# Attention on one core: masked query copy on VectorE, x normalised first, a new order of the fill, ten dummy products

**Profile.** The page is one execution under the profiler, slowest core; times in us unless marked ns, Lnnn a source line. Parts: engine busy times, 40 slices in busy tenths (PEclk is TensorE's granted clock), DMA queues, the critical chain, the costliest instruction groups (busy, mean ns, idle before and its releaser), DMA issues. The chain is left out here.

```text
span 522.4 us, 8884 instructions
## 1 busy us (share of the span) xinstructions
PE 428.9 (82%) x2712; PEld 248.4 (48%) x2712; DVE 304.3 (58%) x819; ACT 252.3 (48%) x560; POOL 203.4 (39%) x375
## 2 busy tenths in 40 slices
PE   5989998799689975964976988759999799986965
PEld 4634444455344434534964644525555534444433
DVE  5046664457736656479745488884235546645864
ACT  3137775543366661475304544234333356663577
POOL 3284542218355425007032367541437264542100
PEclk9559999989989999887997999875999979997997
DMA  7810000000000000000000000000000000000001
GB/s 187 211 55 1 0 1 1 1 0 1 0 2 3 0 1 0 1 1 0 1 1 0 2 1 0 1 2 0 0 2 0 2 0 1 0 3 2 0 1 40
DMA packets 16629, 6.87 MB, mean 13 GB/s; under 512 B 7866, under 2 KB 16464, under 8 KB 16592
## 3 DMA queue, kind: packets, MB, share of 16 engines
q1 hardware_dynamic: 16592, 6.41, 4.7%
HBM read 5.88 MB, written 0.52 MB: 12 GB/s over the span
## 5 line engine op out<-in xcount | busy, mean ns | idle before, releaser
L1485 DVE TENSOR_REDUCE q_tok_max<-bank_nat 128x8 f32<-128x1024 f32 x48 | 56.5, 1218 | 21.4 <-PE bank_nat L1782 21.4
L726 ACT ACTIVATE arena<-bank_skq 128x1024 f32<-128x1024 f32 x48 | 49.2, 1024 | 38.7 <-PE bank_skq L1805 38.7
L1805 PE MATMUL bank_skq<-arena 64*128 64x512 f32 x192 | 59.3, 696 | 3.3 <-DVE arena L1498 2.0
L550 POOL TENSOR_TENSOR arena<-arena 128x512 f32<-128x512 f32 x24 | 32.2, 1345 | 52.7 <-DVE arena L1611 31.6
L809 ACT ACTIVATE arena<-bank_nat 128x512 f32<-128x512 f32 x28 | 16.7, 598 | 50.8 <-PE bank_nat L1937 50.8
L1611 DVE TENSOR_TENSOR arena<-arena,bank_nat 128x512 f32<-128x512 f32 x24 | 16.3, 687 | 39.6 <-ACT arena L809 33.0
L1936 PE MATMUL bank_nat<-xn_group_feat,w_gate 128*128 128x512 f32 x56 | 33.2, 678 | 0.0
L509 POOL COPY v_placed<-v_tok 128x64 f32<-128x64 f32 (+1 forms) x48 | 9.9, 242 | 59.2 <-PE bank L1818 55.5
L1937 PE MATMUL bank_nat<-xn_group_feat,w_up 128*128 128x512 f32 x56 | 32.0, 655 | 0.0
L1507 DVE RECIPROCAL rden<-bank 128x16 f32<-128x16 f32 x24 | 6.2, 258 | 41.8 <-PE bank L1827 41.8
L1782 PE MATMUL bank_nat<-arena,q_feat 32*128 32x512 f32 x192 | 29.9, 686 | 0.0
(11 more groups left out here) (352 smaller groups left out, 1006.1 us busy)
## 6 DMA issues: line engine op xcount, KB each, us to landing
x_res<-in_x_dram SPq DMA_DIRECT2D x2, 256.0 KB, 3.0
ctx_tok<-in_ctx_dram SPq DMA_DIRECT2D x1, 512.0 KB, 5.3
t_nat<-in_L_ffn_w_dram SPq DMA_DIRECT2D x2, 256.0 KB
w_gate<-in_L_ffn_Wg_dram SPq DMA_DIRECT2D x1, 512.0 KB, 4.1
w_up<-in_L_ffn_Wu_dram SPq DMA_DIRECT2D x1, 512.0 KB, 4.9
w_down<-in_L_ffn_Wd_dram SPq DMA_DIRECT2D x1, 512.0 KB, 4.1
w_gate<-in_L_ffn_w_gate_dram SPq DMA_DIRECT2D x1, 256.0 KB, 3.3
w_up<-in_L_ffn_w_up_dram SPq DMA_DIRECT2D x1, 256.0 KB, 3.6
```

The costliest lines, as they stand in the source:

```text
L550: g.tensor_tensor(H[:, Q % 2, :], HU[:, r % 2, :], WB[:, r % 2, :], ALU.mult).then_inc(S["h_ready"], 1)
L726: s.activation(flat(PTs[:, k, r]), SKQ[:, :], ACT.Exp, scale=ATT_SCALE).then_inc(S["exp_done"], 1)
L1485: last = v.tensor_reduce(top, sc, AX.X, ALU.max)
L1805: mm(B[4 + i][:, :], KL[rows, k, r], QZ[rows, r].rearrange("p j q -> p (j q)"), start=True, stop=True).then_inc(S["skq_done"], 1)
```

**Starting point.**

| | us |
|---|---|
| median of 3 runs (519.52 to 527.35) | 521.89 |
| the profiled execution's own time | 524.17 |
| span in its trace | 522.4 |
| TensorE busy (PE) | 428.9, 82% |
| VectorE busy (DVE) | 304.3, 58% |
| ScalarE busy (ACT) | 252.3, 48% |
| GpSimd busy (POOL) | 203.4, 39% |

**Task.**

```python
x = x + _L0_xattn_ref(_layernorm(x), ctx, ctx, ...)   # biases bq, bk, bv, bo
x = x + _L0_ffn_ref(_layernorm(x), ...)               # mixture of 8 experts
x = x + _L1_xattn_ref(_layernorm(x), ctx, ctx, ...)   # no biases
x = x + _L1_ffn_ref(_layernorm(x), ...)               # quantised
x = x + _L2_xattn_ref(_layernorm(x), ctx, ctx, ...)   # recurrent
x = x + _L2_ffn_ref(_layernorm(x), ...)               # mixture of 16 experts
x = x + _L3_xattn_ref(_layernorm(x), ctx, ...)        # bias bo
x = x + _L3_ffn_ref(_layernorm(x), ...)               # ternary, convolution

# the attention of layer 0; those of 1 and 3 are the same with fewer biases
Q = (query @ Wq.T + bq).reshape(B, S, H, Hd).transpose(0, 2, 1, 3)
K = (key @ Wk.T + bk).reshape(B, S, H, Hd).transpose(0, 2, 1, 3)
V = (value @ Wv.T + bv).reshape(B, S, H, Hd).transpose(0, 2, 1, 3)
attn = softmax(Q @ K^T / sqrt(Hd))
out = (attn @ V).transpose(0, 2, 1, 3).reshape(B, S, D) @ Wo.T + bo
```

**Modification.** The odd half of the masked copy moves from ScalarE to VectorE: two operations in the first attention, one of twice the size in the others. `norm_x` comes ahead of the copy; TensorE transposes x (`xt`) ahead of the first `shifted` and turns back ahead of the second; ScalarE copies the transposed x ahead of its first `exp`. In the first attention, x and the context are loaded in two halves each, the context's second half and its keys are made ready after the first scores, and the values after the first tile's two `shifted`; the value bias is multiplied into the output bias (`ob_done`) and no longer added to the values. The experts' constants move on GpSimd from the fill to behind the loop and, for the second expert stage, to the later constants. In the second and third attention the statistics of the last four tiles move behind the second `row_max`, and ten dummy products are issued in the first tile. Cut to its core:

```diff
         def job_bank(j):

-            return [MK, MY, OB, MX][j % 4] if j < 7 else QB[j % 4]
+            return [OB, MK, OB, MK, MY, MY, MY][j] if j < 7 else QB[j % 4]
...
+            def tokens(t):
+                sp.dma_start(X[:, 4 * t:4 * t + 4, :], A["x"][4 * t:4 * t + 4].rearrange("b t d -> t b d")).then_inc(dma[f"x{t}"], 16)
+
+            def context(t):
+                sp.dma_start(CTX[:, 4 * t:4 * t + 4, :], A["ctx_1024"][4 * t:4 * t + 4].rearrange("b t d -> t b d")).then_inc(
+                    dma[f"ctx{t}"], 16)
+
+            tokens(0)
+            context(0)
             for j, n in enumerate("q k v o".split()):
                 sp.dma_start(WN[:, 0, j, :], A[f"L0_xattn_W{n}"]).then_inc(dma["att0"], 16)
-            for j, n in enumerate("q k".split()):
+            for j, n in enumerate("q k v".split()):
                 sp.dma_start(bqk[:, j:j + 1], A[f"L0_xattn_b{n}"].rearrange("(p a) -> p a", a=1)).then_inc(dma["b0"], 16)
-            sp.dma_start(brow[:, :], A["L0_xattn_bv"].rearrange("(a n) -> a n", a=1)).then_inc(dma["b0"], 16)
+            tokens(1)
+            context(1)
...
                         keys_by_side(a, T, 1)
+                        if a == 0 and T.first:
+                            values(a, T)
                         values(a, T, 1)
                     if a != 1:
                         output_bias(a, T)
-                    if a == 0 and T.first:
-                        moe_constants()
                     if T.has(-2):
                         rstd_of(ATT[a] + 1, T, -2)
+                    if a > 0 and T.first:
+                        rstd_group(ATT[a], 1)
                 if a == 0:
                     pool.wait_ge(dve_const, 4)
-                    pool.wait_ge(su_evac, 4)
+                    pool.wait_ge(su_evac, 3)
                     keys_by_head(a, Tile(0, first=True))
                     keys_by_side(a, Tile(0, first=True))
                     keys_by_head(a, Tile(0, first=True), 1)
-                    values(a, Tile(0, first=True))
-                    pool.wait_ge(dma["b0"], 5 * 16)
                 tiles(pool, body, steps, 6, lead=2)
+                if a == 0:
+                    moe_constants(moes[0])
...
-                def q_odd(T):
-
-                    n = NT * a + T.t
-                    act.wait_ge(S["qz_even"], C + n + 1)
-                    act.wait_ge(S["skq_done"], C + 4 * n)
-                    for j in range(4):
-                        if a == 0:
-                            last = s.activation(QZ[:, 1, j, :], MX[:, P:2 * P], ACT.Identity, scale=blk[:, 1, j:j + 1], bias=bq_odd[:, j:j + 1])
-                        else:
-                            last = s.activation(QZ[:, 1, j, :], MX[:, P:2 * P], ACT.Copy, scale=blk[:, 1, j:j + 1])
-                    last.then_inc(S["qz_odd"], 1)
-
                 def exp(T, r):

                     n, k = NT * a + T.t, T.k
...
                 def body(T):
                     if T.has(-2):
                         ot(T, -2)
-                    q_odd(T)
-                    exp(T, 0)
                     if T.has(2):
                         xt(T, 2)
+                    exp(T, 0)
+                    if a == 0 and T.first:
+                        evac(flat(VT[:, 0, 0:4]))
                     if T.has(-1):
                         oraw(T, -1)
                     if T.has(2):
                         q(T, 2)
                         q_tok(T, 2)
                     exp(T, 1)
+                    if a == 0 and T.first:
+                        evac(flat(VT[:, 0, 4:8]))
...
                 def run():
                     s.activation(warm[:, 1:2], warm[:, 0:1], ACT.Exp)
+                    xt(Tile(0), 1)
                     if a == 0:
-                        evac(flat(VT[:, 0, 4:8]))
-                    xt(Tile(0), 1)
+                        evac(CT[:, 512:1024])
                     q(Tile(0), 1)
                     q_tok(Tile(0), 1)
+                    if a == 0:
+                        evac(flat(KT[:, 0, 4:8]), bias=bqk[:, 1:2])
...
-                def q_even(T):
+                def q_blocks(T):

                     n = NT * a + T.t
                     dve.wait_ge(S["qx_done"], C + n + 1)
-                    dve.wait_ge(S["skq_done"], C + 4 * n - 2)
-                    qx = MX[:, 0:P].unsqueeze(1).to_broadcast([P, 4, P])
-                    heads = blk[:, 0].unsqueeze(2).to_broadcast([P, 4, P])
+                    dve.wait_ge(S["skq_done"], C + 4 * n)
                     if a == 0:
-                        v.scalar_tensor_tensor(QZ[:, 0], qx, bq_even[:, :], heads, ALU.add, ALU.mult).then_inc(S["qz_even"], 1)
+                        for r in range(2):
+                            qx = MX[:, r * P:(r + 1) * P].unsqueeze(1).to_broadcast([P, 4, P])
+                            v.scalar_tensor_tensor(QZ[:, r], qx, [bq_even, bq_odd][r][:, :], blk[:, r].unsqueeze(2).to_broadcast([P, 4, P]),
+                                                   ALU.add, ALU.mult).then_inc(S["qz_ready"], 1)
                     else:
-                        v.tensor_tensor(QZ[:, 0], qx, heads, ALU.mult).then_inc(S["qz_even"], 1)
+                        qx = MX[:, 0:2 * P].rearrange("p (r q) -> p r q", r=2).unsqueeze(2).to_broadcast([P, 2, 4, P])
+                        v.tensor_tensor(QZ[:, :], qx, blk[:, :].unsqueeze(3).to_broadcast([P, 2, 4, P]), ALU.mult).then_inc(S["qz_ready"], 2)
...
                 def body(T):
-                    q_even(T)
                     if T.has(2):
                         norm_x(T, 2)
+                    q_blocks(T)
                     if T.has(-2):
                         add(T, -2)
                     if T.has(1):
                         row_max(T, 1)
+                    if a > 0 and T.first:
+                        stats_group(layer, 1)
                     if T.has(-2):
                         new_stats(T, -2)
                     if T.has(-1):
...
                 def first():
                     norm_x(Tile(0))

-                def begin():
+                def begin(last_add):
                     norm_x(Tile(0), 1)
+                    last_add()
                     row_max(Tile(0))
...
                 def finish(gq):
                     dve.wait_ge(S["down_done"], C + m.q0 + (gq + 1) * m.chunks)
-                    update_group(m.layer, [OB, MY][gq][:, :], gq)
+                    add_group([OB, MY][gq][:, :], gq)
+                    if gq == 0:
+                        stats_group(m.layer + 1, gq)

                 def run():
                     if m.m == 0:
-                        dve.wait_ge(consts, 8)
                         router(0)
                     for q in range(2 * m.chunks):
                         if q == m.r1:
...
                             block_weights(q - 3)
                         else:
                             ternary_weights(q - m.chunks)
-                    attention_begin()
-                    finish(1)
+                    attention_begin(lambda: finish(1))
...
+            dve.wait_ge(S["ob_done"], C + 1)
+            v.tensor_tensor(bo[:, 0, :], bo[:, 0, :], MY[:, 0:P], ALU.add).then_inc(dve_const, 1)
+            begin0(lambda: None)
...
-            def setup_v(a, h, bias):
+            def setup_v(a, h):
                 b = job()
                 for t in range(4):
                     o = b[:, t * P:(t + 1) * P]
-                    last = mm(o, CT[:, (4 * h + t) * P:(4 * h + t + 1) * P], WT[:, a, 2, :], start=True, stop=not bias)
-                    if bias:
-                        last = mm(o, ones[0:1, :], brow[:, :], start=False, stop=True)
+                    last = mm(o, CT[:, (4 * h + t) * P:(4 * h + t + 1) * P], WT[:, a, 2, :], start=True, stop=True)
                 last.then_inc(su_done, 1)
...
             pe.wait_ge(consts, 7)
-            pe.wait_ge(dma["ctx"], 16)
+            pe.wait_ge(dma["ctx0"], 16)
             turn_four([CTX[:, t, :] for t in range(4)])
-            turn_four([CTX[:, t, :] for t in range(4, 8)])
             pe.wait_ge(dma["att0"], 4 * 16)
             turn_four([WN[:, 0, j, :] for j in range(4)])
-            pe.wait_ge(su_evac, 3)
+            pe.wait_ge(su_evac, 2)
+            setup_k(0, 0)
             pe.wait_ge(dma["b0"], 5 * 16)
-            for h in range(2):
-                setup_k(0, h)
+            mm(MY[:, 0:P], bqk[:, 2:3].to_broadcast([P, P]), WT[:, 0, 3, :], start=True, stop=True).then_inc(S["ob_done"], 1)
...
                 def body(T):
+                    if a > 0 and T.first:
+                        keep_warm(OB, 6)
                     turn(T)
                     if T.has(-2):
                         ot(T, -2)
...
                         scores(T, 1)
                     if T.has(-2):
                         y(T, -2)
-                    shifted(T, 0)
                     if T.has(2):
                         xt(T, 2)
+                    shifted(T, 0)
+                    if a == 0 and T.first:
```

(84 more changed lines are left out.)

16 lines of the change are left out of this document (4 added, 12 removed).

**Estimate beforehand.** The prediction took TensorE, waiting or at half clock in three places, as the limit; gains of 7 us at the start, 7 in the loop and 5 in the later fills sum to 19, so 503 us, range 494 to 513.

**After the run.** The edit saved 4.0% of the run time.

The changed kernel takes 499.97 us (median of 4 runs, 499.03 to 501.19) against 521.84 for the kernel before: a ratio of 0.9596, 95% interval [0.9556, 0.9637], 21.9 us less. The profiled execution took 499.63 us, with a span of 497.8 and a mean granted clock of 0.940; the profiled execution of before had 0.904.

A forecast was written before the change was run, and what follows sets the result against it.

The forecast's parts named there:

- 7 us at the start: Start: first scores some 10 us earlier without bias products and with values moved, less 3 us for the values: 7 us gained.
- 7 in the loops: Loop: hiding two TensorE waits, half perhaps returned, leaves 0.35 us in about 20 tiles, a gain of 7 us.
- 5 in the two later fills: Second and third fill: no wait for the mask and a higher clock gain 2.5 us each net of dummies, 5 us.
- the bias products go: Start: eight bias products at about 0.7 to 0.8 us each leave TensorE's path, saving 5.8 us entirely.
- the values, moved behind the first scores, fill waits of TensorE: Start: the eight value products move behind the first shifted scores, where TensorE was said to wait anyway.
- The return, 3 us for the values: Start: of some 10 us by which the first scores come earlier, 3 us were allowed to come back for the values.
- The waits named: Loop: TensorE waits 0.46 us for the normalised output and 0.40 us for transposed x per tile; reordering should hide both.
- The half given back to a new wait for ScalarE's copy of the output: Loop: a new TensorE wait for ScalarE's output copy may return half the gain, leaving 0.35 us per tile.
- the copy on VectorE: Loop: the masked copy was said to fit VectorE's slack; no cost was put on it in the sum.
- The wait of 0.98 us for VectorE's copy: Later fills: statistics precede the mask on VectorE, so TensorE waited 0.98 us; its removal is part of 2.5 us per fill.
- gave the clock to the dummies: Later fills: dummies were to keep up the clock, which was 0.66 there; part of 2.5 us per fill net of them.
- The way to the other side: Copy and turning back lengthen TensorE's waits, 0.4 us net in 24 tiles; dummies delay fills, start gains little: 532 us.

**Why the prediction was right, and which of its steps missed.**

The prediction, 503 us with a range of 494 to 513, held the 499.97 measured. It summed three gains: 7 us at the start (0 to the scores of tile 2 in the first attention), 7 in the loops (in each of the three attentions from the scores of tile 2 to those of tile 7) and 5 in the two later fills (from the scores of tile 0 to those of tile 2). The traces show 9.2, 8.3 and 6.4, and 0.7 in the rest, 24.6 us between the two spans. All three gains are there, each larger, and in each a part came about otherwise than the prediction said.

**The main cause: the start, 9.2 us, and in it the removal of the eight bias products.** The prediction had two parts here: the bias products go (5.8 us), and the values, moved behind the first scores, fill waits of TensorE. Only the first part holds, and it was too small. When the kernel before was run without its bias products, and so without the value bias in its result, and with the values in their old place, the first scores started at 16.40 us and not 24.36, as early as after the whole change (16.46). Its time fell from 521.46 to 510.38 us; the interval is wide, a ratio of 0.9739 to 0.9994, and one of the four runs took 517.10. When the products were put back in the changed kernel, in the new place, it took 511.13 us and not 499.97, and the eight pairs of value and bias product took 4.7 us more than eight value products, so moving the values did not hide them. The medians thus differ by about 11 us in either place, but the traces give only 8.0 and 4.7 us of it to the products themselves; where the rest lies is not shown. (In the first of these runs the start gained 13.3 us, as the stretch behind the first scores ran at full clock.) Their price was read from the duration of one, 0.79 us at half clock; the cost of one is that of the pair less that of a value product among its like. At full clock a pair takes 0.83 us and a value product alone 0.25, so one costs 0.58 us, eight 4.6 us. Before the change most of that stretch ran at half clock, where a pair took 1.45 us (15.67 to 17.12); a value product among its like took 0.47 at half clock (four from 28.79 to 30.66 us, with the odd half of the copy back on ScalarE). That makes 0.98 us for one and 7.8 for eight, about the 8.0 us measured.

The return, 3 us for the values, was put too high: four take 1.0 us in the new place, eight 2 us. But the context's second half and its keys moved behind the first scores too, 3.4 us with a wait of 0.8 in it (18.74 to 19.60 and 20.49 to 22.99), and the sum had no term for them. So no run shows a gain from the rest of the rearranged start. From the first scores to those of tile 2 the changed kernel took 13.75 us, in part at half clock; the kernel before took 15.05, at half clock, and without the bias products alone 9.69, at full clock. The halved loads and GpSimd's later constants were not run by themselves.

**The loop, 8.3 us.** The waits named, 0.46 us for the normalised output and 0.40 for the transposed x, are gone, and the mechanism held: TensorE bounds the tile (busy 31.55 of the first loop's 32.75 us after the change), and ordering hides its waits. The size was composed of two errors that cancelled: 0.35 us in 20 tiles was forecast; measured are 0.55 us in the 15 tile intervals of the three loops (8.3 us). The half given back to a new wait for ScalarE's copy of the output did not occur in the loop: that copy runs from 40.73 to 41.11 us, and TensorE turns it back at 41.17 straight behind its own product. It does occur in the drains behind the loops, 0.5 us at a time: in the five traces with the new order the first drain took 19.5 us, wherever the copy stood, and 18.6 in the four with the old order, so 0.9 us of the gain are lost there. What is new in the loop is a wait for the masked copy ahead of transposing x, 0.18 us of the weight load in one tile (44.63) and 0.64 us of the product in another (51.67). The prediction treated the copy on VectorE as harmless beside the order; the runs show that the two are a pair. With the old order alone put back, the three loops took 107.12 us, with the odd half alone back on ScalarE 109.71 (of which one tile at half clock makes up 2.4), with both undone 105.18, and with both in place 97.10. Half of the change is worse than none: with the old order the shifted scores wait 0.37 us for the 1.21 us copy; with the copy on ScalarE the early transposing waits 0.65 to 1.10 us for it. Only in the first attention, where the copy is two operations, was the old order no worse (35.01 us against 35.24 with both undone).

**The fills, 6.4 us.** The wait of 0.98 us for VectorE's copy, which stood behind the statistics, is down to 0.40 us in the second fill, that of 0.91 us for the transposed x is gone, and the clock, 0.75 in both fills before, is 1.00. The clock is the larger part: in the run of the old kernel without bias products the third fill, its code untouched, happened to keep the clock at 1.00 and took 10.71 us, 2.3 less than 13.03. Of the remaining 0.9 us to 9.85, 0.7 belong to copy and order: with these two undone, and the dummies and the moved statistics kept, a fill took 10.54 us at a clock of 1.00. The prediction gave the clock to the dummies. The traces speak for it without settling it: in the five kernels with dummies all ten fills stood at 1.00, and of the eight fills in the four kernels without, two did and six stood at 0.74 to 0.84. In the changed kernel without its dummies the second fill fell to 0.84 and took 0.8 us more, while the third kept 1.00 and took 0.2 us less. That kernel took 506.09 us all the same, 6.1 more, with 7.2 us of the spans' 7.3 in later stages whose instructions are unchanged and whose granted clock was lower; that the dummies cause this is not shown, and the cause is open.

**The way to the other side** was that copy and turning back each make TensorE wait longer, 532 us. With the old order alone put back the kernel took 517.54 us, with the odd half alone back on ScalarE 518.72: these waits are large when one of the two stands without the other. In the changed kernel what is left of them, up to 0.64 us for the copy in a loop tile and 0.5 us for turning back in a drain, is less than the waits that went.

**What does not add up.** The loop's part is worth 8.3 us in loops in both kernels, but added to the kernel before it moved the medians by 2.9 us (ratio 0.9966, up to 1.001), and taken from the changed kernel by 14.7 us. In the latter's trace, 5.7 us of the 14.5 lie behind the loops of the second and third attention, and 4.6 of them behind the drains, in stages that no edit touches. With the drains, these stretches took 226.6 to 232.9 us and 61.8 to 64.6 us in nine traces; a change here moves the time by some microseconds through them, up or down, and no single run's time is the price of one part. The lengths of the touched stages are the safer measure: with no clock lost in them, the three loops took 97.05 to 97.13 us in three kernels with the new code, and 105.18 to 105.41 in three with the old.

**What to carry to other kernels.**

A tiny product among large ones is not priced by its own duration: take the distance between the starts of its neighbours with it and without it, and fold a bias into a later constant that is added anyway. Where TensorE bounds a pipelined loop, an order that hides its waits and the engine that feeds it are to be changed together, and one tried without the other may show nothing. Price each part by the length of the stage that it touches, cut at the same instruction in both traces, and look at the drain too: the order that gained 8.3 us in the loops cost 0.9 in the first drain.

**What the runs showed that was not expected.**

A product with one row of weights is no cheaper than one with 128, and in turn with such it is dearer. TensorE's weight loads in the run with the bias products back (start, us, engine, line, operation):

```profile
26.21 0.30 PEld L1717 LDWEIGHTS bank<-w_att,ctx_feat 128*128 128x128 f32 x2 [0.76 <-issue]
26.63 0.29 PEld L1719 LDWEIGHTS bank<-b_rows,ones 1*128 1x128 f32 x2
```

The two loads of a one-row product take 0.29 us, those of a 128-row product 0.30, and the products themselves 0.48 and 0.49. The Trainium skill, page "TensorE: Matmul & The Clock Gate", section "LDWEIGHTS (loading the stationary operand)", says that a weight load's time goes by its columns and not by the depth of the contraction; these two rows agree. Starts are 0.41 us apart where the two kinds alternate and 0.25 us apart among value products alone; why the alternation costs more was not tested.

The granted clock of a profile can be wrong at the start of an execution: the window from 0 to 30.21 us of the changed kernel shows 1.00, but its scores take 2.09 us at 16.46 and 1.14 us at 23.36 and 30.21, so part of that stretch ran at half. The same page of the Trainium skill warns, under "Seeing it yourself", that the clock's events in a trace have been seen to be unreliable. Here the durations of equal products served as the check.

Normalising x on VectorE, 0.34 us as a rule, took 1.23 us in one tile beside GpSimd's product for the keys, and TensorE then waited 0.64 us for the masked copy, which makes one tile of the first loop 7.1 us long after the change:

```profile
49.07 1.23 DVE L1058 TENSOR_SCALAR xn<-x_res,mean,rstd 128x128 f32 x1 [0.45 <-POOL rstd L438]
...
49.18 1.04 POOL L490 TENSOR_TENSOR arena<-k_feat,headmask 128x512 f32<-128x512 f32 x1
...
51.67 0.33 PE L1773 MATMUL bank<-ident,xn 128*128 128x128 f32 x1 [0.64 <-DVE arena L1498]
```

The two operations overlap for 1.0 us, and VectorE's ends 0.1 us behind GpSimd's. The same overlap stands in three more tiles of the later loops (from 153.10, 159.44 and 422.40 us, 1.02 to 1.23 us each, each ending 0.1 us behind GpSimd's product). These four tiles took 6.5 to 7.1 us, the other eleven 6.3 to 6.45. That the one holds up the other is read from these overlaps and was not tested by a run.
